# Two score buffers, a 28-column first half of the second top-k, merged limb products and new orders in a fused attention and expert kernel

**Profiler page.** The page is one execution under the profiler, slowest core; times in us unless marked ns, Lnnn a source line. Parts: engine busy times, 40 slices in busy tenths (PEclk is TensorE's granted clock), DMA queues, the critical chain, the costliest instruction groups (busy, mean ns, idle before and its releaser), DMA issues.

```text
span 736.7 us, 19887 instructions
## 1 busy us (share of the span) xinstructions
PE 646.4 (88%) x5653; PEld 500.3 (68%) x5653; DVE 654.6 (89%) x5536; ACT 512.9 (70%) x958; POOL 338.4 (46%) x470
## 2 busy tenths in 40 slices
PE   4798999878888989899999999999999897988776
PEld 3577677657766767677777777777777675765554
DVE  1547899999999999999999999999999999899961
ACT  4776775878776577778778778678678675456531
POOL 2113543545545335653653653653643635235644
PEclk9998999999999879989889889889889898699987
DMA  7300000000000000000000000000000000000000
GB/s 183 124 1 1 2 2 6 5 1 5 6 3 1 3 1 1 5 7 2 4 6 4 3 6 4 4 5 6 1 5 6 2 5 1 5 6 5 1 6 12
DMA packets 9928, 8.44 MB, mean 11 GB/s; under 512 B 2389, under 2 KB 8762, under 8 KB 9690
## 3 DMA queue, kind: packets, MB, share of 16 engines
q1 hardware_dynamic: 9818, 7.16, 3.5%
HBM read 5.63 MB, written 1.52 MB: 10 GB/s over the span
## 4 chain that ended last, share of the span: by engine, by line
DVE 43%; PE 22%; issue 12%; ACT 12%; POOL 6%; POOLq 0%; ACTq 0%; DVEq 0%
DVE idx L1701 7%; DVE rest L1691 7%; DVE top L1686 5%; DVE ohlo L1804 5%; PE wide L421 4%; POOL qks L2228 4%; DVE idx L1706 4%; PE wide L361 3%; DVE top L1696 3%; PE hist L472 3%; PE mid L370 3%; DVE ctop L1762 3%; DVE crest L1768 2%; DVE wh L1807 2%; ACT L962 2%
## 5 line engine op out<-in xcount | busy, mean ns | idle before, releaser
L2228 POOL TENSOR_TENSOR qks<-exs,poss 128x1024 f32<-128x1024 f32 x24 | 57.9, 2414 | 146.5 <-DVE wh L1807 82.3
L1804 DVE TENSOR_SCALAR ohlo<-kt 128x256 bf16<-128x256 bf16 x768 | 106.5, 241 | 0.0
L1701 DVE FIND_INDEX8 idx<-top,scs 128x8 uint32<-128x64 f32 x384 | 76.0, 226 | 0.0
L1706 DVE FIND_INDEX8 idx<-top,rest 128x8 uint32<-128x64 f32 x384 | 75.8, 230 | 0.0
L1691 DVE MATCH_REPLACE8 rest<-top,scs 128x64 f32<-128x64 f32 x384 | 75.5, 215 | 0.2 <-issue 0.2
L2261 POOL TENSOR_TENSOR cell<-sv 128x64 f32<-128x64 f32 (+1 forms) x144 | 58.7, 443 | 26.6 <-issue 23.0
L472 PE MATMUL hist<-wh,ohlo 128*128 128x48 bf16 x1536 | 52.1, 191 | 11.2 <-ACT hs L1075 6.9
L472 PEld LDWEIGHTS hist<-wh,ohlo 128*128 128x128 bf16 x1536 | 48.5, 101 | 17.5 <-issue 10.3
L1075 ACT ACTIVATE hs<-hist 128x384 f32<-128x384 f32 x96 | 41.2, 481 | 25.1 <-PE hist L472 25.1
L1686 DVE MAX8 top<-scs 128x8 f32<-128x64 f32 x384 | 52.7, 213 | 4.0 <-ACT scs L1025 3.8
L344 PE MATMUL wide<-hnTs,wqk 128*128 128x128 f32 x384 | 51.9, 293 | 2.8 <-ACT hnTs L948 2.7
(11 more groups left out here) (196 smaller groups left out, 1934.3 us busy)
## 6 DMA issues: line engine op xcount, KB each, us to landing
hs<-in_xT_dram SPq DMA_DIRECT2D x1, 1536.0 KB
out_dram<-out_sb SPq DMA_DIRECT2D x93, 16.0 KB, 1.5
h_all<-in_txt_dram SPq DMA_DIRECT2D x4, 240.0 KB, 4.4
wqk<-in_wqkT_dram SPq DMA_DIRECT2D x1, 512.0 KB, 3.6
wtok<-in_tok_wT_dram SPq DMA_DIRECT2D x1, 384.0 KB
h_all<-in_txt_dram SPq DMA_DIRECT2D x4, 64.0 KB, 2.0
wv<-in_wvT_dram SPq DMA_DIRECT2D x1, 256.0 KB, 4.2
fwq<-in_ffn_wq_dram SPq DMA_DIRECT2D x1, 256.0 KB
```

Of the source, the lines that this page charges most:

```text
L1701: last = V.max_index(idx[:, n, 0:8], top[:, n, 0:8], scs[:, n, :])
L1706: last = V.max_index(idx[:, n, 8:16], top[:, n, 8:16], rest[:, n, :])
L1804: V.tensor_scalar(ohlo[:, :, i, :], lo, i - MIDDLE, None, ALU.is_equal)
L2228: G.tensor_tensor(qks[:].rearrange("p c i -> p (c i)"), exs[:], poss[:], ALU.add).then_inc(S["qk"], 1)
```

**Starting point.**

| what | before |
|---|---|
| median of 3 runs | 739.56 us (738.46 to 739.76) |
| profiled execution, own time | 738.51 us |
| its span in the profile | 736.7 us |
| VectorE busy | 654.6 us (89%) |
| TensorE matmul busy | 646.4 us (88%) |
| ScalarE busy | 512.9 us (70%) |
| GpSimd busy | 338.4 us (46%) |
| TensorE's granted clock, mean | 0.915 |

**Task.**

```
h = concat(patch_embed(x), txt)                    # 32 x 93 x 128
a = layernorm(h);  q, k = elu(a Wq)+1, elu(a Wk)+1 # 8 heads of 64
h = h + layernorm(a + 0.125 * causal_linear_attention(q, k, v) Wo.T)
n = layernorm(h)
q = head_layernorm(n Wq + bq)                      # 8 heads, two halves of 32
s0, s1 = l2norm(q0) @ keys0.T, l2norm(q1) @ keys1.T   # 64 scores each
top 16 of s0, top 16 of s1; top 16 of the 256 sums; softmax -> w
h = h + sum_k gelu(n . down[idx_k]) * w_k * up[idx_k] # idx = ix0 + ix1
```

**Modification.** The scores get two buffers, used in turn. The order of the candidate cells changes so that the first 28 columns hold all that the first MAX8 of the second top-k needs: it and its MATCH_REPLACE work on 28 columns, and ScalarE copies the other 24 (`late`). The three limb products become one instruction. The floor of the query's norm is taken from the variance that is already there (one transpose of 8 rows) rather than from four 2-column products. The exponential is written in place, one buffer of the gate is left out, `cells` is ten instructions rather than six, and the orders of all engines are new: all warm-up matmuls are gone, the second top-k and the one-hot bins come one turn of the loop later.

```diff
-CELLS = [(4, 4, 1, 1, 0), (1, 15, 0, 1, 5), (0, 1, 0, 16, 20), (1, 1, 1, 7, 36), (2, 2, 1, 4, 43), (4, 1, 2, 1, 51)]
+CELLS = [(1, 15, 0, 1, 5), (0, 1, 0, 16, 20), (1, 1, 1, 3, 0), (2, 2, 1, 1, 3), (1, 1, 6, 2, 36), (6, 2, 1, 1, 38),
+         (1, 1, 4, 2, 41), (4, 2, 1, 1, 43), (2, 2, 2, 3, 45), (4, 1, 2, 1, 51)]
+EARLY = 28
...
-        scs = sb("scs", [P, LISTS, PK])
+        scs = sb("scs", [P, 2, LISTS, PK])
...
             def norms_ps(t, *prior):
+                mm(small[:, 3, 0:NH], vars_[:], ident[0:NH, 0:NH], start=True, stop=True)
                 for c in range(CH):
-                    mm(small[:, 3, 2 * c:2 * c + 2], sqs[:, c, :], i8[:, 0, 0:2], start=True, stop=True)
                     last = mm(small[:, 3, 8 + 4 * c:12 + 4 * c], vsqs[:, c, :], i4[:], start=True, stop=True)
...
             def sigma(t):
                 act.wait_ge(S["var_ps"], t + 1)
+                A(vars_[:], small[0:NH, 3, :], ACT.Identity, bias=eps[0:NH, :])
                 A(sigmas[0:NH, :], small[0:NH, 3, :], ACT.Sqrt, bias=eps[0:NH, :]).then_inc(S["sigma"], 1)
...
+            def late(t):
+                act.wait_ge(S["cells"], t + 1)
+                reuse(act, S["blast"], t)
+                A(crest[:, :, EARLY:NCELL], cell[:, t % 2, 0, :, EARLY:NCELL], ACT.Copy).then_inc(S["late"], 1)
...
-                    last = V.max(ctop[:, h, 0:8], cell[:, t % 2, 0, h, :])
+                    last = V.max(ctop[:, h, 0:8], cell[:, t % 2, 0, h, 0:EARLY])
...
-                    last = V.match_replace(crest[:, h, :], ctop[:, h, 0:8], cell[:, t % 2, 0, h, :], LOW)
+                    last = V.match_replace(crest[:, h, 0:EARLY], ctop[:, h, 0:8], cell[:, t % 2, 0, h, 0:EARLY], LOW)
...
-                for s in range(SPLIT):
-                    last = V.tensor_tensor(wh[:, s], k[:, 2 + s:3 + s].broadcast_to([P, HI, 2 * P]), ohhi[:], ALU.mult)
+                last = V.tensor_tensor(
+                    wh[:],
+                    k[:, 2:2 + SPLIT].rearrange("p s (o t) -> p s o t", o=1).broadcast_to([P, SPLIT, HI, 2 * P]),
+                    ohhi[:].rearrange("p (o i) t -> p o i t", o=1).broadcast_to([P, SPLIT, HI, 2 * P]), ALU.mult)
...
-            for i in range(13, 23):
+            for i in range(12, 24):
...
-                warm(10, fourth[:], "gelu", i - 8)
```

More of the change, by code:

```diff
@@ L539, in _ @@
             hnT_ps(2, "yn", 1)
+            qk_ps(2, "scores", 0)
             pe.wait_ge(S["ld_dn"], 16 * len(DOWN_LOADS))
@@ L571, in _ @@
             kt1(0, "bclT", 0)
-            attn_ps(3, "hn2T", 2)
-            qc_ps(2, "ot", 3)
+            qc_ps(3, "v", 4)
             kt2(0)
-            hnT_ps(4, "yn", 3)
-            vTa_ps(2, "vT", 1)
-            var_ps(2, "hnT", 4)
             kt3(0)
[L579 to L586, removed]
@@ L587, in _ @@
-            hn2T_ps(3, "ngm", 2)
+            at_ps(4, "pos", 4)
+            var_ps(3, "ngm", 2)
+            vTa_ps(3, "vsq", 2)
+            ot_ps(4, "sq", 3)
+            vTb_ps(3)
+            attn_ps(4, "sigma", 3)
             pe.wait_ge(S["wgc"], 1)
-            pe.wait_ge(S["tokc"], 1)
-            hist1(0, "hs2", 0)
-            qc_ps(3, "v", 4)
+            hist1(0, "tokc", 0)
+            scores_ps(3, "at", 4)
+            hnT_ps(5, "yn", 4)
+            hist2(0, "hs1", 0)
             kt1(1, "ktA3", 0)
-            ot_ps(4, "sq", 3)
+            qk_ps(5, "scores", 3)
@@ L594, in _ @@
             kt2(1)
-            var_ps(3, "hn2T", 3)
+            inner_ps(1, "vsq", 3)
+            out_ps(0, "hnT", 5)
             kt3(1)
[L597 to L607, removed]
@@ L608, in _ @@
-            v_ps(5, "ot", 4)
-            warm(5, fifth[:], "ktA3", 1)
-            out_ps(1, "hnT", 5)
+            hn2T_ps(4, "outc", 0)
+            v_ps(5, "ot", 4)
+            norms_ps(3, "hn2T", 4)
+            at_ps(5, "pos", 5)
+            ot_ps(5, "v", 5)
+            hist1(1, "hs2", 0)
+            qc_ps(4, "ot", 5)
+            hist2(1, "hs1", 1)
+            var_ps(4, "ngm", 3)
             inner_ps(2, "gelu", 1)
-            hn2T_ps(4, "outc", 1)
-            qc_ps(4, "v", 5)
-            at_ps(5, "neg", 5)
@@ L635, in _ @@
-            qk_ps(7, "at", 6)
-            hn2T_ps(5, "hnT", 7)
+            hist2(2, "hs1", 2)
+            qk_ps(7, "scores", 5)
+            out_ps(1, "hnT", 7)
             v_ps(7, "ot", 6)
+            inner_ps(3, "vsq", 5)
+            norms_ps(5, "outc", 1)
+            at_ps(7, "pos", 7)
+            out_ps(2, "ngm", 5)
+            ot_ps(7, "v", 7)
+            hn2T_ps(6, "outc", 2)
+            qc_ps(6, "ot", 7)
+            vTa_ps(6, "gelu", 3)
+            var_ps(6, "hn2T", 6)
             kt1(3, "ktA3", 2)
-            qc_ps(5, "v", 7)
+            vTb_ps(6)
@@ L640, in _ @@
+            attn_ps(7, "sigma", 6)
+            scores_ps(6, "at", 7)
             kt2(3)
-            out_ps(2, "hn2T", 5)
+            hnT_ps(8, "yn", 7)
+            qk_ps(8, "scores", 6)
             kt3(3)
[L643 to L651, removed]
@@ L684, in _ @@
[L684 to L688, removed]
-            vTa_ps(8, "vsq", 7)
[L690 to L693, removed]
+            v_ps(8, "sq", 6)
+            hn2T_ps(7, "hnT", 8)
+            norms_ps(6, "hn2T", 7)
+            qc_ps(7, "v", 8)
+            vTa_ps(7, "vsq", 6)
+            kt1(4, "ktA3", 3)
@@ new lines, in _ @@
+            at_ps(8, "pos", 8)
+            var_ps(7, "ngm", 6)
+            kt2(4)
+            ot_ps(8, "sq", 7)
+            vTb_ps(7)
+            kt3(4)
+            attn_ps(8, "sigma", 7)
+            hist1(3, "hs2", 2)
+            scores_ps(7, "at", 8)
+            hnT_ps(9, "yn", 8)
+            hist2(3, "hs1", 3)
+            qk_ps(9, "scores", 7)
+            norms_ps(7, "hnT", 9)
+            hist1(4, "hs2", 3)
+            v_ps(9, "ot", 8)
+            at_ps(9, "pos", 9)
+            hn2T_ps(8, "ngm", 7)
@@ L698, in _ @@
             kt3(5)
[L699 to L702, removed]
+            qc_ps(9, "v", 10)
+            at_ps(10, "scores", 8)
+            var_ps(9, "ngm", 8)
+            ot_ps(10, "sq", 9)
             vTa_ps(9, "vsq", 8)
[L704 to L708, removed]
+            attn_ps(10, "sigma", 9)
@@ L717, in _ @@
             ot_ps(11, "v", 11)
[L718 to L731, removed]
@@ L777, in _ @@
-            warm(8, small[:].rearrange("p a b -> p (a b)"), "sigma", 21)
-            at_ps(23, "neg", 23)
-            norms_ps(21, "sigma", 21)
-            kt2(18)
+                inner_ps(i - 7, "vsq", i - 2)
+                kt2(i - 5)
+                at_ps(i, "pos", i)
+                hist1(i - 6, "hs2", i - 7)
+                norms_ps(i - 2, "outc", i - 8)
+                ot_ps(i, "v", i)
             scores_ps(21, "at", 23)
-            hist1(17, "hs2", 16)
-            inner_ps(16, "vsq", 21)
@@ L784, in _ @@
-            ot_ps(23, "v", 23)
-            warm(4, wide[:, 0, :], "scores", 21)
             attn_ps(23, "ngm", 21)
             hist2(17, "hs1", 17)
-            warm(18, wide[:, 0, :], "scores", 21)
+            inner_ps(17, "gelu", 16)
             hn2T_ps(22, "yn", 23)
             qc_ps(22, "ot", 23)
-            vTa_ps(22, "gelu", 16)
+            kt3(18)
             var_ps(22, "hn2T", 22)
-            kt3(18)
+            vTa_ps(22, "gelu", 17)
+            out_ps(16, "sigma", 22)
+            kt1(19, "ktA3", 18)
@@ L803, in _ @@
             kt3(19)
-            warm(20, mid[:], "sq", 22)
-            hn2T_ps(23, "ngm", 22)
+            hn2T_ps(23, "outc", 17)
+            kt1(20, "ktA3", 19)
+            kt2(20)
             qc_ps(23, "sq", 22)
-            vTa_ps(23, "gelu", 17)
-            hist2(18, "hs1", 18)
-            var_ps(23, "hn2T", 23)
-            kt1(20, "ktA3", 19)
-            vTb_ps(23)
-            out_ps(17, "sigma", 23)
-            warm(10, wide[:, 0, :], "scores", 22)
-            norms_ps(23, "outc", 17)
@@ L1141, in _ @@
             std2(1)
-            vsq(0)
             yn(1)
@@ L1146, in _ @@
             std3(1)
-            gelu(0)
+            vsq(0)
             hn2(1)
             neg(2)
-            hn2T(1)
+            exp(2)
             pos(2)
             v(2)
-            exp(2)
+            hn2T(1)
+            gelu(0)
             sq(1)
+            nstd(0)
+            at(2)
             sigma(1)
-            nstd(0)
             idx_f(0)
+            ot(2)
+            vT(1)
+            hn(3)
+            std2(2)
+            yn(2)
+            hnT(3)
             vsq(1)
-            vT(1)
-            at(2)
+            scores(1)
+            v(3)
+            std3(2)
+            late(0)
             es(0)
-            ot(2)
-            std2(2)
-            hn(3)
-            yn(2)
-            scores(1)
-            hnT(3)
-            act.wait_ge(S["set_pool"], 1)
-            sel(0)
-            std3(2)
-            ctexp(0)
+            hn2(2)
             neg(3)
@@ L1214, in _ @@
-            ot(4)
-            vT(3)
-            outc(0)
-            vsq(3)
-            hs2(1)
-            scores(3)
```

(553 more changed lines are left out.)

902 lines of the change are left out of this document (309 added, 593 removed).

**Outcome.** The kernel now needs 2.1% more time.

| | before | after |
|---|---|---|
| median | 739.01 us (738.06 to 739.76, 4 runs) | 756.17 us (750.33 to 759.66, 4 runs) |
| profiled execution, its span | 738.51, 736.7 | 757.34, 755.6 |
| VectorE busy | 654.6 | 644.6 |
| TensorE matmul busy | 646.4 | 597.8 |
| ScalarE busy | 512.9 | 543.3 |

The changed kernel is slower: ratio 1.0214, 95% interval 1.018 to 1.0248. Three kinds of lines of the page after follow: busy time, VectorE's share in 40 slices, and the granted clock in the same slices (tenths).

The account below looks back on a forecast made before the run. The prediction took VectorE, busy 654.6 of 736.7 us, to bound the kernel. From 739.6 us it took 14 for less work and 5 for less waiting, and added 1 for the tail: 721 us, range 709 to 732.

Parts of the forecast that it names:

- VectorE's work falls by 14 us: Second top-k's first MAX8 and MATCH_REPLACE save 9.6 us, two fewer limb-product starts say 4.5; all on the path.
- The estimate for a saved start (60 to 120 ns): Limb products on VectorE: two of three starts disappear, 48 starts giving 3 to 6 us, say 4.5.
- A tile takes 26.5 us: Steady stage: one tile takes 26.5 us, so ten tiles pass in 265 us.
- the idle time that the forecast put at 3.5%: VectorE's steady idle time, some 14 us over 15 tiles, of which a third may go.
- rival: Without warm-ups TensorE's clock falls to about 0.7, a tile takes about 27.5 us, near 760 us; slower had chance 0.09.
- All of it lies on the path, and waits shrink too: VectorE's 14 us less work all shortens the kernel; shorter waits for the attention output save 5 us more.
- the 5 forecast: VectorE's steady idle time: a third of some 14 us may go, 5 us, as it waits less for attention output.
- This alone moves little: TensorE loses warm-up matmuls and 2-column products, about 3.4 us a tile; busy 95.1 of 100 us, little direct gain.
- 1 us in the end stage: The tail, without its warm-up matmuls, may run at a lower clock: plus 1 us.

**Why the prediction was wrong.**

The forecast was 721 us with 0.88 for faster; the kernel took 756, 2.1% slower than before. The main cause is the removal of the ten warm-up matmuls (matmuls whose result nobody uses) in each turn of the loop: with these put back alone, the changed kernel took 741.8 us (ratio to the kernel before 1.0019), 14 of the 17 us. That makes it only as fast as the kernel before; the other 21 us to the forecast lie mainly in the start and the end.

The figures by stage come from one profiled execution of each kernel. "The loop" is here the stretch of eleven tiles between VectorE's limb product (one-hot bins times the limbs of the weights) of tile 6 and that of tile 17; the start lies ahead of it, the end stage behind it. From before to after the start grew by 9.4 us, the loop changed by -0.5 (300.8 to 300.3) and the end stage grew by 10.0.

- **VectorE's work falls by 14 us: right for the three operations, 10 in all.** The MAX8 and the MATCH_REPLACE on 28 rather than 52 columns gave back 5.0 and 4.9 us, the merged limb products 3.8; VectorE's whole busy time fell by 10, and where the other 4 went wasn't traced. The estimate for a saved start (60 to 120 ns) measured 79 ns (3.8 us over 48). The Trainium skill, "VectorE: DVE Perf Modes", section on the TRN2 errata, has a table with a fixed part of 58 cycles for each instruction and sets a measured one of about 150 cycles against it; at 0.96 GHz these are estimates of 60 and 156 ns. The measured saving lies between them.
- **A tile takes 26.5 us: misread.** That is VectorE's work in a tile. A tile took 27.3 us (300.8 over eleven), and the difference is the idle time that the forecast put at 3.5%. The sum of the forecast hardly uses the 26.5, but its rival does.
- **All of it lies on the path, and waits shrink too: right only while the clock holds.** With the new pieces in the old orders, with warm-up matmuls, the loop took 286.1 us rather than 300.8: 6.6 from less work, 8.1 from less waiting, more than the 5 forecast. That kernel took 733.4 us (ratio 0.9882, 0.9815 to 0.9949) and not less, as its start was 7.7 us longer; the forecast had no term for the start.
- **"This alone moves little", of TensorE's removed matmuls: this is the step that failed.** The forecast counted warm-up matmuls as load to be shed, at no loss but 1 us in the end stage. Without them the loop of the changed kernel took 300.3 us, and with them 287.0. That line also adds a wait for a PSUM bank; but in the old orders with the same pieces, where all waits stayed and only the matmuls went, the loop grew from 286.1 to 295.1 us.
- **The rival, a granted clock of 0.7 in the loop and 760 us, came close in its time by luck and missed in its mechanism.** It had a tile at 27.5 us, and only against the misread 26.5 does that give 20 us; against the 27.3 that a tile took before, it gives about 4. The loop's mean clock was 0.91 without warm-up matmuls, above the 0.89 of the kernel before. With them in the new orders it was 0.98. The mean hides what hurts: TensorE at 1.2 GHz just where the attention output is due, which VectorE waits for.

VectorE's waits from 330 to 590 us show it (waited for: us in total, times, longest). Before:

```profile
DVE stats L1635 <- PE small L379: 9.4, 10, 1.5
```

After:

```profile
DVE stats L1555 <- PE small L381: 9.9, 5, 2.8
DVE floor_n L1589 <- PE small L432: 2.7, 8, 0.6
```

The changed kernel with the loop's ten warm-up matmuls:

```profile
DVE stats L1556 <- PE small L381: 1.8, 3, 0.6
```

From 320 to 590 us TensorE was at 1.2 GHz in thirteen stretches after the change, and in three with the loop's ten put back. Right behind each of these three stands one of VectorE's three waits of about 0.6 us. Of the thirteen, five lie ahead of a wait for the attention output of 1.3 to 2.9 us (the waits ended at 347, 376, 456, 511 and 540 us); behind the eight others no wait of VectorE was over 0.6 us.

One of the five, in three windows of 6 us (bounds, length, busy us of PE, PEld, DVE, ACT, POOL, clock):

```profile
364.00:370.00 6.00, 5.03 (x71) 4.41 (x71) 5.39 (x58) 5.94 (x10) 3.87 (x5) 0.87 0.05 12
370.00:376.00 6.00, 6.00 (x28) 4.95 (x25) 3.35 (x36) 3.80 (x9) 3.13 (x10) 0.56 0.01 3
376.00:382.00 6.00, 3.95 (x56) 3.35 (x54) 5.80 (x54) 4.52 (x11) 3.33 (x6) 1.00 0.00 0
```

From 370 to 376 us the clock is 0.56, TensorE is busy for all 6 us, and VectorE works only 3.35. TensorE's timeline there (start, length, what) shows what it did:

```profile
365.84 0.76 PE L474 MATMUL hist<-wh,ohlo 128*128 128x48 bf16 x24
367.52 0.35 PE L430 MATMUL small<-ident,vars_ 8*128 8x8 f32 x2 [0.92 <-ACT out_sb L1035]
367.80 1.28 PE L432 MATMUL small<-i,vsqs 128*128 128x4 f32 x8
369.01 1.98 PE L372 MATMUL mid<-atm,vs 128*64 128x128 f32 x16
370.92 3.78 PE L423 MATMUL wide<-kbd,vTs 128*128 128x256 f32 x8
374.49 0.64 PE L379 MATMUL small<-hns,ident 128*128 128x128 f32 x2
374.92 1.25 PE L381 MATMUL small<-wo,ots 128*128 128x128 f32 x8
```

The clock fell at about 368.5 us. Before that TensorE had run the small histogram products, waited 0.92 us for an output copy, and begun the 8-column and 4-column products of the norms. Then the eight score products took 3.78 us, and they stand ahead of the attention output (L379, L381) that VectorE needs. At full clock such a group took 1.92 us in the kernel before:

```profile
495.99 1.92 PE wide L421 x8
```

Two stretches that no wait of VectorE followed, from 324 and from 351 us, fell on the q and k projections of a tile: these took 3.58 and 3.15 us, and 1.95 at full clock. Over the loop, the projection's matmuls averaged 354 ns after

```profile
L346 PE MATMUL wide<-hnTs,wqk 128*128 128x128 f32 x160 | 28.4, 354 | 0.0
```

and 275 with the loop's ten put back:

```profile
L346 PE MATMUL wide<-hnTs,wqk 128*128 128x128 f32 x160 | 19.5, 275 | 0.0
```

The Trainium skill, "TensorE: Matmul & The Clock Gate", section "HAM oscillation — how this bites in real kernels", ties a fall of the clock to gaps in which TensorE idles. This trace agrees only in part: there is a wait ahead of this fall, but of 0.92 us. The kernel before also ran at 1.2 GHz once in every tile (in slices of 3 us its clock was 0.50 at 326, 353, 380 and 407 us), with TensorE busy 94% of the loop; its fall at 324.7 us came 0.2 us into a wait of 0.83 us, and TensorE's longest wait in the 14 us ahead of that was 0.26 us.

Why did the same removal cost the kernel before nothing in its loop? Its warm-up matmuls didn't hold the clock there, so there was nothing to lose:

| pieces, orders | warm-up matmuls in the loop | loop, us | VectorE works | idles | clock |
|---|---|---|---|---|---|
| old, old (before) | yes | 300.8 | 291.1 | 9.7 | 0.89 |
| old, old | no | 301.2 | 290.5 | 10.7 | 0.88 |
| new, old | yes | 286.1 | 284.5 | 1.6 | 0.95 |
| new, old | no | 295.1 | 285.7 | 9.4 | 0.90 |
| new, new (after) | no | 300.3 | 285.4 | 14.9 | 0.91 |
| new, new | yes | 287.0 | 284.6 | 2.4 | 0.98 |

With the new pieces and warm-up matmuls VectorE idles 2 us, in every other kernel 9 to 15. So the saving on VectorE and the removal on TensorE can't be added up: the second undid the first. Which of the new pieces lets the warm-up matmuls hold the clock, no run shows.

The start and the end stage hold the rest. The start was 9.4 us longer than before, and 7.7 of it also came with the new pieces in the old orders, where VectorE waited 4.2 us more for the attention output and 3.3 more for the norms. Putting 42 warm-up matmuls back into the new start shortened it from 303.9 us to 298.9 in one kernel and to 300.6 in another. The end stage was 10.0 us longer at a clock of 0.68, where the forecast had 1 us. Removing the warm-up matmuls cost 7.2 us there in the kernel before and 3.6 with the new pieces in the old orders. Yet putting them into the new end stage made it longer by 7 to 12 us (the same end stage in two kernels, so a difference of some 4 us is within the spread). How its 10 us divide between the clock and the new order isn't settled: other places for them weren't tried. Nor was it tried which of the new pieces lengthens the start.

**What to carry to other kernels.**

Matmuls that compute nothing can still hold the time of a loop whose bound is another engine; before they are removed, ask which product feeds the bounding engine and what it takes at 1.2 GHz, since a stretch's mean clock doesn't tell. Measure their worth in the kernel that is to ship: here the ten were worth nothing in the old loop and 9 or 13 us with the new pieces. So when work is taken from the bounding engine, run that saving with the second engine's load unchanged first. Warm-up matmuls spread by guess over a sparse end stage cost more than they gave.

**What the runs showed of the hardware that wasn't expected.**

- The granted clock fell although TensorE was busy 94% of the time: 0.89 over the loop of the kernel before at 282.7 of 300.8 us busy, and no lower (0.88) when its warm-up matmuls were gone and busy time was 263.7. In the changed loop ten such matmuls a turn moved it from 0.91 to 0.98.
- A higher mean clock didn't mean less time: the end stage with warm-up matmuls ran at 0.83 for 158.8 us, without them at 0.68 for 151.4.
- The spread between executions was mostly larger with the new pieces: 738.06 to 739.76 us before (736.52 to 742.51 in 13 later ones), 750.33 to 759.66 after, 725.3 to 735.13 for the new pieces in the old orders; but 764.11 to 764.61 for the changed kernel with warm-up matmuls at its start and end.
